# Pacing the attention gathers by their landings, and setting up and clearing in fewer steps, in a two-layer graph network

**Trace summary.** The page is one execution under the profiler, slowest core; times in us unless marked ns, Lnnn a source line. Parts: engine busy times, 40 slices in busy tenths (PEclk is TensorE's granted clock), DMA queues, the critical chain, the costliest instruction groups (busy, mean ns, idle before and its releaser), DMA issues. The chain is left out here.

```text
span 4695.3 us, 104437 instructions
## 1 busy us (share of the span) xinstructions
PE 4300.9 (92%) x30666; PEld 2605.1 (55%) x30666; DVE 3659.8 (78%) x10843; ACT 1443.1 (31%) x3213; POOL 3307.2 (70%) x3483
## 2 busy tenths in 40 slices
PE   5999999999999999998997899999999899999897
PEld 4333333333333333333896676677666676777665
DVE  8777777777777777775675788888888888888887
ACT  4111111111111111111453344444444444444444
POOL 2777777777777777776333777777777777777774
PEclk8999999999999999999998888888888888788888
DMA  6444444444444444444774444444444444444443
GB/s 249 130 132 132 131 130 132 132 130 131 132 132 132 129 132 131 131 130 110 287 295 176 122 125 122 125 125 123 124 123 123 125 124 123 125 122 125 125 123 84
DMA packets 372901, 649.75 MB, mean 138 GB/s; under 512 B 123028, under 2 KB 242918, under 8 KB 372824
## 3 DMA queue, kind: packets, MB, share of 16 engines
q0 software_dynamic: 168960, 476.88, 35.9%
q1 hardware_dynamic: 203864, 171.98, 12.2%
HBM read 546.90 MB, written 101.68 MB: 138 GB/s over the span
## 5 line engine op out<-in xcount | busy, mean ns | idle before, releaser
L884 POOL DMA_INDIRECT sub_xg<-y_rows,sub_meta x1668 | 1595.1, 956 | 516.6 <-issue 443.5
L2024 POOL DMA_INDIRECT ord_xg<-xpa_rows,ord_meta x1666 | 1595.7, 958 | 511.0 <-issue 465.4
L2092 PE MATMUL ord_a<-ord_xg,ord_sel 128*128 128x264 f32 x3332 | 1143.7, 478 | 115.2 <-DVE ord_xg L2455 114.2
L934 PE MATMUL sub_a<-sub_mids,sub_sel 128*32 128x128 f32 (+1 forms) x13344 | 1008.0, 310 | 103.1 <-DVE sub_mids L1092 102.3
L2092 PEld LDWEIGHTS ord_a<-ord_xg,ord_sel 128*128 128x128 f32 x3332 | 722.7, 238 | 254.4 <-DVE ord_xg L2455 127.0
L1092 DVE TENSOR_TENSOR sub_mids<-sub_w,sub_xg 128x384 f32<-128x384 f32 x1668 | 846.3, 550 | 0.0
L1087 DVE TENSOR_TENSOR sub_mids<-sub_w,sub_xg 128x256 f32<-128x256 f32 x834 | 352.0, 422 | 567.1 <-DMA sub_xg<-y_rows,sub_meta 401.1
L1001 ACT ACTIVATE sub_agg_s<-sub_a 128x256 f32<-128x256 f32 x556 | 213.3, 384 | 1740.2 <-PE sub_a L948 1733.0
L934 PEld LDWEIGHTS sub_a<-sub_mids,sub_sel 128*32 128x32 f32 x13344 | 310.5, 108 | 674.0 <-issue 362.6
L914 PE MATMUL sub_w<-sub_fc,sub_ht 64*128 64x256 f32 x3336 | 587.3, 429 | 0.3 <-issue 0.3
L2455 DVE TENSOR_TENSOR ord_xg<-ord_xg,ord_prob 128x1024 f32<-128x1024 f32 x476 | 510.4, 1072 | 0.0
(11 more groups left out here) (191 smaller groups left out, 4353.6 us busy)
## 6 DMA issues: line engine op xcount, KB each, us to landing
sub_sum_rows<-sub_agg_s SPq DMA_DIRECT2D x139, 256.0 KB
sub_xg<-y_rows,sub_meta POOLq DMA_INDIRECT x1668
ord_xg<-xpa_rows,ord_meta POOLq DMA_INDIRECT x1666
ord_x_rows<-x_rows SPq DMA_DIRECT2D x119, 128.0 KB
out_dram<-ord_res SPq DMA_DIRECT2D x119, 128.0 KB
xpa_rows<-mid_proj SPq DMA_DIRECT2D x14, 924.0 KB, 5.3
lin_xt<-in_x_t_dram SPq DMA_DIRECT2D x14, 896.0 KB, 11.2
y_rows<-lin_yb SPq DMA_DIRECT2D x14, 896.0 KB, 10.1
```

The lines of the kernel that those rows point to most:

```text
L884: nc.gpsimd.indirect_dma_start(xg[:, b, k], None, y, bass.IndirectOffsetOnAxis(ids[:, b, 0, k:k + 1], 0))\
L934: mm = nc.tensor.matmul(a[ROWS * m:ROWS * (m + 1), 0:w].rearrange("p (q f) -> p q f", f=MUL), sel[:, b, k, m], of, start=(j == 0), stop=False,
L2024: nc.gpsimd.indirect_dma_start(xg[:, b, k], None, xpa, bass.IndirectOffsetOnAxis(ids[:, b, k:k + 1], 0))\
L2092: mm = nc.tensor.matmul(psum_a[b % 2][:, 0:WIDE], sel[:, b, k], xg[:, b, k], start=(k == 0), stop=(k == TILES - 1 and not has(i, b, -1)), ...
```

**Timings so far.**

| what | value |
|---|---|
| profiled execution, its time / its span | 4697.73 / 4695.3 us |
| GpSimd (POOL) busy | 3307.2 us, 70% |
| TensorE (PE) busy | 4300.9 us, 92% |
| VectorE (DVE) busy | 3659.8 us, 78% |
| convolution starts / middle phase starts / attention starts | 94.3 / 2228.6 / 2542.8 us |
| last eviction of the projection by ScalarE | starts in the row at 76.77 us |
| 2600 to 4500 us (attention): POOL, PE, DVE, ACT busy | 1441.3, 1751.2, 1642.1, 812.5 us |
| the same stretch: granted clock, DMA share | 0.84, 0.46 |

**Task.**

```python
# layer 1 (convolution), then x = layernorm(x + layer1)
y0 = x0 @ lin1_w0 * a * inv_mul;  y1 = einsum('nuc,uv->nvc', x1, lin1_w1) * a * inv_mul
w = silu(edge_scalars @ fc_w1 / sqrt(8)) * 1.679 @ fc_w2 / sqrt(64)
mids = products of w, y[edge_src] and edge_attr            # 512 values an edge
agg = segment_sum(mids, edge_dst) / sqrt(20)
out = sin(pi/8) * (x @ sc_w) + cos(pi/8) * (agg @ lin2_w)
# layer 2 (attention), then x = layernorm(x + layer2)
xp = (x @ lin_w).reshape(N, 8, 32)
alpha = leaky(a_i[dst] + a_j[src]);  alpha = softmax of alpha over the edges of one dst
out = segment_sum(xp[src] * alpha, dst)
out = elu(layernorm(out) * ln_w + ln_b) + x
```

**Patch.** It has three parts. In attention each of the 14 gathers of a group, taken in pairs, gets a semaphore per pair; before each pair GpSimd also waits until the pair before the last has landed, and ScalarE waits for seven semaphores where it had one. The phase of constants goes into the projection's block: its loads are issued ahead of the projection's, its arithmetic is put between the projection's, and the last 21 of the 98 node tiles (EARLY_ROWS = 98 - 21 = 77) get their table rows at the start of VectorE's work in the middle phase. Semaphores are cleared in ranges of neighbouring numbers and not one by one; those of convolution and attention are handed to an outer phase that is cleared once at the end, so that nothing is cleared between convolution and the middle phase. Four blocks no longer drain GpSimd at their end.

```diff
+EARLY_ROWS = NODE_TILES - 3 * BATCH
     def __exit__(self, *e):
-        if e[0] is None:
+        if e[0] is None and self.kept is None:
             self.clear()
     def sem(self, name):
-        s = self.stack.enter_context(self.nc.semaphore(f"{self.name}_{name}"))
-        self.sems.append(s)
+        owner = self if self.kept is None else self.kept
+        s = owner.stack.enter_context(self.nc.semaphore(f"{self.name}_{name}"))
+        owner.sems.append(s)
     def clear(self):
         self.nc.gpsimd.dma_reset()
-        for s in self.sems:
-            self.nc.gpsimd.sem_clear(s)
+        numbers = sorted(s.num for s in self.sems)
+        first = 0
+        for n in range(1, len(numbers) + 1):
+            if n == len(numbers) or numbers[n] != numbers[n - 1] + 1:
+                self.nc.gpsimd.sem_clear(range(numbers[first], numbers[n - 1] + 1))
+                first = n
         self.nc.all_engine_barrier()
-def constants(nc, io, c):
-    with Phase(nc, "const") as ph:
...
# projection
-        with nc.Block() as block:
+        with nc.Block(no_gpsimd_drain=True) as block:
...
+                for name in ("sub_first", "sub_last", "first_dst", "last_dst"):
+                    sp.dma_start(c[name][:], io[name].rearrange("(o n) -> o n", o=1)).then_inc(loaded, 16)
+                sp.dma_start(c["factor"][:], io["node_factor"]).then_inc(loaded, 16)
                 for s in range(2):
                     load(s)
...
-                for t in range(NODE_TILES):
+                for t in range(EARLY_ROWS):
                     if t > 1:
                         dve.wait_ge(moves, t - 1)
                     nc.vector.scalar_tensor_tensor(out=passed[:, t % 2], in0=c["sub_place_b"][:, 0],
                                                    scalar=node[:, t:t + 1], in1=c["sub_place_b"][:, 1],
                                                    op0=ALU.is_le, op1=ALU.mult,
                                                    accum_out=moved[:, t:t + 1]).then_inc(moves, 1)
...
# middle phase
                     for s in range(BATCHES):
+                        if BATCH * s == EARLY_ROWS:
+                            pool.wait_ge(late_rows, NODE_TILES - EARLY_ROWS + 1)
...
+                if chunks == 5:
+                    for t in range(EARLY_ROWS, NODE_TILES):
+                        n = t - EARLY_ROWS
+                        if n > 1:
+                            dve.wait_ge(late_rows, n - 1)
+                        nc.vector.scalar_tensor_tensor(out=passed[:, t % 2], in0=c["sub_place_b"][:, 0],
+                                                       scalar=c["node"][:, t:t + 1], in1=c["sub_place_b"][:, 1],
+                                                       op0=ALU.is_le, op1=ALU.mult,
+                                                       accum_out=c["moved"][:, t:t + 1]).then_inc(late_rows, 1)
...
                 in_pairs(dve, BATCHES, pair, 2)
# attention
+    FLIGHT = 2
...
-        rows_in = [ph.sem(f"rows_in{b}") for b in range(TURN)]
+        rows_in = [[ph.sem(f"rows_in{b}_{u}") for u in range(HALF)] for b in range(TURN)]
...
                             if k % 2 == 0 and has(i, b, -TURN):
                                 wait_alone(pool, agg_done, TILES * (g - TURN) + k + 2)
+                            u = k // 2 - FLIGHT
+                            if k % 2 == 0 and (u >= 0 or has(i, b, -1)):
+                                of, turns = (b, i) if u >= 0 else ((b - 1) % TURN, i + (b - 1) // TURN)
+                                wait_alone(pool, rows_in[of][u % HALF], 32 * (turns + 1))
                             nc.gpsimd.indirect_dma_start(xg[:, b, k], None, xpa,
                                                          bass.IndirectOffsetOnAxis(ids[:, b, k:k + 1], 0))\
-                                .then_inc(rows_in[b], 16)
+                                .then_inc(rows_in[b][k // 2], 16)
...
-                    act.wait_ge(rows_in[b], 16 * TILES * (i + 1))
+                    for u in range(HALF):
+                        wait_alone(act, rows_in[b][u], 32 * (i + 1))
...
-        constants(nc, io, c)
         project_sources(nc, io, c, y, att)
...
-            convolve_in_order(nc, io, c, y, sub_sums)
-            end_convolution(nc, io, c, sub_sums, x1, xpa, att, 5)
-            attend_in_order(nc, io, c, xpa, att, x1, out)
+            with Phase(nc, "fit") as kept:
+                convolve_in_order(nc, io, c, y, sub_sums, kept)
+                end_convolution(nc, io, c, sub_sums, x1, xpa, att, 5)
+                attend_in_order(nc, io, c, xpa, att, x1, out, kept)
```

More of the change, by code:

```diff
@@ L110, with __init__ @@
 class Phase:
-    def __init__(self, nc, name):
-        self.nc, self.name, self.stack, self.sems = nc, name, ExitStack(), []
+    def __init__(self, nc, name, kept=None):
+        self.nc, self.name, self.stack, self.sems, self.kept = nc, name, ExitStack(), [], kept
     def __enter__(self):
@@ L139, in clear @@
         self.nc.gpsimd.dma_reset()
-        for s in self.sems:
-            self.nc.gpsimd.sem_clear(s)
-        self.nc.all_engine_barrier()
-def constants(nc, io, c):
-    with Phase(nc, "const") as ph:
-        loaded, ramped, zeroed, made = ph.sem("loaded"), ph.sem("ramped"), ph.sem("zeroed"), ph.sem("made")
-        ones = ph.sb("ones", [P, P])
-        with nc.Block() as block:
[L151 to L205, removed]
@@ L225, in project_sources @@
         yb = ph.sb("yb", [P, DEEP, BATCH, FEAT])
-        node = ph.sb("node", [P, NODE_TILES])
-        moved = ph.sb("moved", [P, NODE_TILES])
+        node, moved = c["node"], c["moved"]
+        ones = ph.sb("ones", [P, P])
         passed = ph.sb("passed", [P, 2, SUBS])
@@ L241, in project_sources @@
         zeroed, w_in = ph.sem("zeroed"), ph.sem("w_in")
+        loaded, ramped, one_made, made = ph.sem("loaded"), ph.sem("ramped"), ph.sem("one_made"), ph.sem("made")
+        factored, placed, fitted = ph.sem("factored"), ph.sem("placed"), ph.sem("fitted")
         numbered, spread, taken, moves = ph.sem("numbered"), ph.sem("spread"), ph.sem("taken"), ph.sem("moves")
@@ L276, in _ @@
                 nc.vector.memset(w[:], 0.0).then_inc(zeroed, 1)
+                nc.vector.memset(c["one_row"][:], 1.0).then_inc(made, 1)
+                nc.vector.memset(c["ln_eps"][:], LN_EPS).then_inc(made, 1)
+                dve.wait_ge(loaded, 80)
+                nc.vector.memset(c["first_dst"][:, 0:1], 0).then_inc(made, 1)
+                nc.vector.memset(c["sub_first"][:, 0:1], 0).then_inc(made, 1)
+                nc.vector.tensor_scalar(c["factor8"][:], c["factor"][:], 1.0 / math.sqrt(MUL), None,
+                                        ALU.mult).then_inc(factored, 1)
+                nc.vector.memset(c["sub_place"][:, 1, 0:1], 0.0).then_inc(made, 1)
+                dve.wait_ge(made, 5)
+                nc.vector.tensor_tensor(c["sub_step"][:], c["sub_first"][:, 1:], c["sub_first"][:, 0:-1],
+                                        ALU.subtract).then_inc(made, 1)
+                nc.vector.tensor_copy(c["sub_place"][:, 0, :], c["sub_first"][:]).then_inc(made, 1)
+                dve.wait_ge(made, 7)
+                nc.vector.tensor_scalar(c["sub_place"][:, 1, 1:], c["sub_step"][:], -float(GROUP_SUBS), 1.0, ALU.mult,
+                                        ALU.add).then_inc(placed, 1)
+                dve.wait_ge(placed, 1)
+                later = c["sub_place"][:, 1, GROUP_SUBS::GROUP_SUBS]
+                nc.vector.tensor_scalar(later, later, float(P - GROUP_SUBS), None, ALU.add).then_inc(placed, 1)
                 for k in range(4):
@@ L286, in _ @@
                 nc.vector.tensor_copy(c["start_b"][:], psum_place[:, 0:GROUPS]).then_inc(starts_done, 1)
+                for to, last, first in (("reach", "last_dst", "first_dst"), ("sub_reach", "sub_last", "sub_first")):
+                    nc.vector.tensor_tensor(c[to][:], c[last][:], c[first][:], ALU.subtract).then_inc(fitted, 1)
+                nc.vector.tensor_tensor(c["step"][:], c["first_dst"][:, 1:], c["first_dst"][:, 0:-1],
+                                        ALU.subtract).then_inc(fitted, 1)
+                dve.wait_ge(fitted, 3)
+                for n, of in enumerate(("reach", "step", "sub_reach", "sub_step")):
+                    nc.vector.tensor_reduce(c["spans"][:, n:n + 1], c[of][:], AX, ALU.max).then_inc(fitted, 1)
+                dve.wait_ge(fitted, 7)
+                nc.vector.tensor_copy(c["span"][:], c["spans"][:, 0:1]).then_inc(fitted, 1)
+                nc.vector.tensor_scalar(c["spans"][:, 1::2], c["spans"][:, 1::2], -1.0, None, ALU.add)\
+                    .then_inc(fitted, 1)
+                dve.wait_ge(fitted, 9)
+                nc.vector.tensor_scalar(c["spans"][:, 2:4], c["spans"][:, 2:4], float(WINDOW // ROWS), None,
+                                        ALU.mult).then_inc(fitted, 1)
+                dve.wait_ge(fitted, 10)
+                nc.vector.tensor_reduce(c["fit_f"][:], c["spans"][:], AX, ALU.max).then_inc(fitted, 1)
```

(61 more changed lines are left out.)

**Predicted.** The prediction took attention to be bound by GpSimd's issue of gathers, so gains come only at the phase ends. Its terms, -15 -2 -2 -5 -3 -3 +7 +5 = -18 us, gave 4681 us, range 4660 to 4730 us.

**After the run.** About level: a run takes 0.2% more time than it did.

The changed kernel took 4706.46 us, median of 28 runs (4700.62 to 4718.47), against 4698.76 us for the kernel before, median of 28 runs. The ratio is 1.002, with a 95% interval of 1.0014 to 1.0026: slower by 0.2%, where 0.4% faster was forecast. The profiled execution took 4702.68 us with a span of 4700.7 us, near the low end of its runs, so the trace shows 5.4 us of the 7.7 us between the two medians.

A forecast was written before the change was run, and what follows sets the result against it.

The forecast's parts named there:

- the waits can gain nothing: Attention: GpSimd's issue of gathers sets the pace, so the new wait can take nothing away and can only add time.
- 0.6 to 0.9 us are left before the wait binds: Attention: landing takes 2.9 to 3.2 us of the 3.8 us before the next pair, leaving 0.6 to 0.9 us.
- 5 us for late landings: Attention: the new wait is met nearly always; 5 us are allowed for gathers that land late.
- a met wait is free: Attention: the existing wait before every second gather leaves no mark on the steady 0.30 us between gathers.
- The gain at the seams: Phase ends: -15 -2 -2 -5 -3 -3 us, with 7 us coming back in the middle phase.
- Taking 21 of 98 node tiles out of the projection: Projection's end: set by VectorE's node rows, 0.73 us a tile; taking out 21 saves 15 us.
- the merged constants: Projection: putting the constants into its block saves some 2 us more.
- The barrier between convolution and middle phase: Between convolution's last store, issued by 2220.1, and the next phase at 2228.6: 5 us come off.
- the one before attention: Seam between middle phase and attention: 3 us come off.
- the end of the kernel: End of the kernel: 3 us come off.
- The 21 late rows: Start of the middle phase: 15 us ahead of VectorE's first work, which waited about 8 us anyway; 7 us come back.
- The other side: Attention: landings over 3.8 us; 0.3 us a pair gives near 4930 us, 0.05 about 4720; slower by over 0.2%, chance 0.22.

**Why the prediction was wrong.**

**The main cause of the outcome: in attention GpSimd was already the limit, and the new wait for the pair before the last leaves it too little time.** GpSimd issues the gathers in pairs, and with the change each pair waits until the pair before the last has landed. The gathers follow each other every 1.262 us, and 1666 of them fill 2102 us of the attention. With the waits they took 2127 us, and without them, all else of the change kept, 2103 us. The whole kernel took 4684.4 us without the waits, 18.0 us less than the kernel before on that chip; with them it took 4706.5 us and was 0.2% slower than the kernel before.

**That the waits can gain nothing was right.** The prediction said that the gathers' issue bounds attention, and that only a loss was open there. With the waits alone put into the old kernel it took 4734.5 us, 32 us more than without them.

**The step that failed: that 0.6 to 0.9 us are left before the wait binds.** The prediction took the time from a gather's start until ScalarE is released by its data, 2.9 to 3.2 us, and set it against the 3.8 us between the start of a gather and that of the third one behind it, which waits for its landing. But GpSimd needs longer than ScalarE to do something with a landing. When each pair was made to wait for the pair just before, its first gather started 3.57 us (median) after the last start it waited on, while the landings were at 2.8 us. Some 0.8 us pass between the landing and the next gather's start, 0.72 us of them after GpSimd's wait had ended. Three steps are 3.79 us, so what is left is 0.22 us, and not 0.6 or more. The changed kernel says nearly the same: its wait ended 0.91 us (median) before its gather, so only 0.19 us were left over those 0.72 us, and 46 gathers whose wait ended later than usual were late for it. The page "Perfetto Trace Analysis" of the Trainium skill, section "DMA Instruction — SWDGE (GPSIMD)", says that the row of a DMA that GpSimd issues ends when the descriptors are written, and that the move of the data is not in it; the trace agrees, with 0.96 us for the row and 2.8 us to the landing. The page "DMA: Bandwidth & Descriptors" of the Trainium skill, section "Anatomy of one DMA — SWDGE (gpsimd) path", fits the time of such a DMA with 2.0 us plus its bytes over 436,000; for 128 rows of 1056 bytes that is an estimate of 2.3 us, and the measured 2.8 us decides.

**The term "5 us for late landings" was 24.7 us in the trace.** So much longer did the 1666 gathers take from first to last. It has two parts. 55 gathers in front of which the wait stands were late by 11.6 us together, 46 of them by landings later than usual. The other 13.1 us are something the prediction did not know of: every sixtieth gather costs GpSimd 0.72 us more. That shows in full, 0.72 or 0.73 us at 26 gathers, when each pair waits for the pair just before; with the change as made it shows by 0.51 us in the mean; and with the wait moved one pair further back, or with no wait, not at all. A difference of 0.72 and 0.22 is 0.50, so the mean is the part that the remaining time does not cover. With the wait one pair further back the delay is still there and hidden. GpSimd takes in instructions ahead of its work, and this stream, otherwise 4.9 us ahead of the gathers, is only 3.4 us (median) ahead just behind the 26, while the gathers there start on time. The wait for the pair before the last leaves too little of that lead. In the kernel before, whose stream was 15.3 us ahead, nothing of the delay can be seen, so it isn't shown that it is there. What causes it stays open. It isn't the loading of instructions: the changed kernel's trace has no packet of the instruction queues from 2713 to 4567 us, and 24 of the 26 delays lie in there.

**That a met wait is free was right, but proved less than it was used for.** The old wait for a free buffer left the gap at 0.30 us, but it was met 15.3 us (median) before its gather. The new one left no mark either when it asked for the pair three back: 4683.4 us, as fast as without it. The prediction took from this that the new wait would be free as well. It is free if it was met well ahead, and not if it is met 0.22 us ahead.

**The gain at the seams, where one phase ends and the next begins, was nearly right.** The prediction had 23 us for them after what comes back in the middle phase, which has to compute the table rows of the 21 node tiles; 18.0 us were measured without the waits. Taking 21 of 98 node tiles out of the projection ended that work 15.2 us earlier, as forecast, but the convolution began only 13.0 us earlier, where 19 were forecast: the merged constants gained next to nothing, since their arithmetic stands ahead of the node rows on VectorE (the first of these starts at 18.9 us, where it was 19.1), and the projection's last store, waited for until 78.3 us, became the end of the phase. The barrier between convolution and middle phase came 3.9 us sooner (5 forecast), the one before attention 2.4 us (3 forecast), and the end of the kernel came 3.3 us sooner after the last work of ScalarE (3 forecast). The 21 late rows gave back about 3 us in the middle phase (309.6 us from its first load to its last store, where it was 306.8) and not 7.

**The other side had been named, and priced too unlikely.** The prediction worked out that 0.05 us a pair lost would give about 4720 us, because GpSimd has no slack to make up a late start. It was 24.7 us over 833 pairs, 0.03 us a pair. The measured 4706.5 us lies inside the stated range of 4660 to 4730 us, but on the side that had a chance of 0.22.

What stays open: why most of the small delays under the wait fall on the first places of a group of 14 gathers (46 of 55 at the first, third and fifth), and why, when each pair waits for the pair just before, 61 of the 71 longest waits stand in front of the ninth. Stores and loads of SyncE's queue go out once a group and may be the reason, but this wasn't tried.

**What to carry to other kernels.**

A limit on transfers in flight costs nothing only if it is met well before the issuing engine needs it: compare it with the time from one issue to the next issue that depends on it, measured on the issuing engine (3.57 us here), and not with the time at which another engine is released (2.9 us). On an engine that sets the pace, leave room beyond the mean for its own rare work: one more pair in flight (three back in place of two) took the whole loss away. A forecast with several small gains at the ends of phases should look for what stands next to each: the landing of the projection's last store came only 3.1 us behind the end of the shortened work, and took 2.2 of the 15.2 us away.

**What the runs showed of the hardware.**

Every sixtieth indirect DMA on GpSimd in attention costs it 0.72 us more (26 times, 0.72 or 0.73 us each, when each pair waits for the one just before), counted by gathers and not by time: the distance is the same 60 gathers whether they take 76 us (two pairs in flight) or 147 us (one pair). In the stream of instructions it is a pause of 1.5 us (1.77 us in place of 0.27). It doesn't show in the gathers while the stream is 4.9 us ahead of them.

A gather on GpSimd that waits for a landing starts about 0.8 us after it (3.57 us less 2.8 us), 0.72 us of that after the wait itself has ended, while an activation on ScalarE started 2.9 us after the gather's start, within 0.1 us of the usual landing. Without waits for landings, GpSimd's stream was 15.3 us ahead of its gathers, which is twelve of them.

At the start of the middle phase, while VectorE ran the 21 late rows, ten gathers took 1.13 us of GpSimd's time each; the five behind them, and those at the same place before the change, took 0.96 us. That VectorE's work is the reason was not tried.
